# An adaLN block on eight cores: the second phase's transfers in another order

**Trace summary.** One profiled execution on the slowest core, in us unless ns is written; L12 is line 12 of the kernel. 1 busy time (PEld: TensorE's weight loads), 2 busy tenths in 40 slices (PEclk: granted clock), 3 DMA queues, 4 the chain that ended last, 5 costly groups with the idle time before them and its releaser, 6 DMA issues.

```text
span 504.6 us, 5517 instructions; the slowest of 8 cores (495.4 to 504.6 us)
## 1 busy us (share of the span) xinstructions
PE 387.8 (77%) x1820; PEld 175.5 (35%) x1856; DVE 286.2 (57%) x510; ACT 233.7 (46%) x338; POOL 76.3 (15%) x127
## 2 busy tenths in 40 slices
PE   0345759879999998998773099999999999806824
PEld 0211234435545453343321044444444444302311
DVE  3476637373157755786473046675757767623952
ACT  1632575986772336852764023666427653110300
POOL 1100325240000000001011011121212112210330
PEclk9985669989999999998998589999999999966986
DMA  8999999879999998733059927667684675896693
GB/s 186 333 346 340 333 337 311 308 260 308 327 297 318 313 321 322 147 62 44 0 227 284 316 29 129 142 107 123 112 163 85 142 146 85 166 139 54 112 140 98
DMA packets 46813, 101.13 MB, mean 200 GB/s; under 512 B 30000, under 2 KB 30016, under 8 KB 40384
## 3 DMA queue, kind: packets, MB, share of 16 engines
q1 hardware_dynamic: 40960, 79.25, 53.5%
q0 software_dynamic: 5824, 21.51, 23.7%
HBM read 70.32 MB, written 24.14 MB: 187 GB/s over the span
## 4 chain that ended last, share of the span: by engine, by line
PE 48%; DMA 26%; DVE 9%; SPq 6%; ACT 5%; issue 3%; POOL 2%; POOLq 0%; DVEq 0%
PE pb L918 15%; PE pb L894 14%; PE pb L959 9%; DMA xqT<-xqb 8%; DMA stage<-wv 7%; PE pb L946 6%; DMA rows<-gb_c 4%; SPq L439 3%; DMA silr<-c_row 2%; DMA out_tm<-xr 2%; DVE h L708 2%; DMA stage<-wmod_b 1%; SPq L358 1%; PE pb L903 1%; ACT xh L765 1%
## 5 line engine op out<-in xcount | busy, mean ns | idle before, releaser
L959 PE MATMUL pb<-fq,xqT 128*128 128x512 bf16 x253 | 65.2, 407 | 51.7 <-DMA xqT<-xqb 51.3
L946 PE MATMUL pb<-wo_s,u_s 128*128 128x512 bf16 x249 | 59.8, 383 | 3.7 <-DVE u_s L662 3.4
L918 PE MATMUL pb<-h,wq_s 128*128 128x512 bf16 x253 | 61.0, 383 | 0.3
L615 DVE SCALAR_TENSOR_TENSOR junk<-stage,silr 128x1024 f32<-128x1024 f32 x32 | 39.2, 1224 | 38.7 <-DMA stage<-wmod_b 38.0
L918 PE MATMUL pb<-h,wu_s 128*128 128x512 bf16 x251 | 60.4, 384 | 0.3
L894 PE MATMUL pb<-wv_s,h 128*128 128x512 bf16 x248 | 58.9, 387 | 0.4
L959 PEld LDWEIGHTS pb<-fq,xqT 128*128 128x128 bf16 x256 | 25.8, 103 | 87.0 <-issue 61.2
L726 DVE SCALAR_TENSOR_TENSOR h<-pb,xs,rows 128x512 f32<-128x512 f32 x32 | 23.6, 746 | 52.3 <-PE pb L959 52.3
L894 PE MATMUL pb<-wk_s,h 128*128 128x512 bf16 x203 | 48.2, 392 | 0.4 <-issue 0.2
L840 ACT ACTIVATE xq<-h,cst,rs 128x1024 f16<-128x1024 f32 x16 | 19.8, 1240 | 55.7 <-DVE rs L716 55.7
L657 DVE SCALAR_TENSOR_TENSOR q_s<-rn,pb 128x512 bf16<-128x512 f32 x32 | 21.9, 684 | 38.8 <-ACT rn L815 38.6
(11 more groups left out here) (85 smaller groups left out, 511.4 us busy)
## 6 DMA issues: line engine op xcount, KB each, us to landing
stage<-wmod_b SPq DMA_DIRECT2D x16, 1024.0 KB, 7.2
xr<-x_tm SPq DMA_DIRECT2D x24, 512.0 KB, 7.2
wa<-wmod_a SPq DMA_DIRECT2D x8, 1024.0 KB, 24.3
out_tm<-rows SPq DMA_DIRECT2D x15, 512.0 KB, 8.7
out_tm<-xr POOLq DMA_DIRECT2D x15, 512.0 KB, 7.9
out_tm<-h POOLq DMA_DIRECT2D x15, 512.0 KB, 6.2
stage<-wk SPq DMA_DIRECT2D x4, 1024.0 KB, 23.0
stage<-wv SPq DMA_DIRECT2D x4, 1024.0 KB, 22.3
```

The costliest lines, as they stand in the source:

```text
L615: t = dve.scalar_tensor_tensor(out=junk[:], in0=stage[n % SR][:, 1024 * d:1024 * d + 1024], scalar=1.0, in1=silr[:], op0=ALU.mult, op1=ALU ...
L918: t = pe.matmul(pb[BANK[s]][:], w[:, dc, 128 * ec:128 * ec + 128], h1[:, i, dc], start=(dc == 0), stop=(dc == NC - 1))
L946: t = pe.matmul(pb[BANK[s]][:], u_s[i % 2][:, dc, 128 * j:128 * j + 128], halves(wo[:, dc], hf), start=(dc == 0), stop=(dc == NC - 1))
L959: t = pe.matmul(pb[BANK[s]][:], xqT[g % 2][:, ic], halves(fq[:, ic], hf), start=(ic == 0), stop=(ic == NC - 1))
```

**Timings so far.**

| what | value |
| --- | --- |
| median of the runs | 506.25 us |
| the profiled execution | 506.25 us |
| its span on the slowest core (core 2) | 504.6 us (cores 495.4 to 504.6) |
| TensorE matmul busy | 387.8 us, 77% |
| VectorE, ScalarE, GpSimd busy | 57%, 46%, 15% |
| DMA queue of SyncE (q1), of GpSimd (q0) | 53.5% and 23.7% of 16 engines' span |
| Wf matmuls' idle time before them | 51.7 us, 51.3 of it for the transfer xqT<-xqb |
| adding x (out_tm<-xr), median to landing | 7.9 us, 15 times |
| reload or load of x (xr<-x_tm), median to landing | 7.2 us, 24 times |

**Task.**

```python
mod = (silu(c) @ wmod).reshape(8, 6, 1, 1024)
sa, ca, ga, sb, cb, gb = (mod[:, i] for i in range(6))
ga, gb = gated(ga), gated(gb)                    # sign(.) * max(|.|, 0.25)
h = layernorm(x) * (1 + ca) + sa
q, k = relu(h Wq') / 8, relu(h Wk') / 8          # 16 heads of 64
v, u = h Wv', silu(h Wu')
out = rms_norm(q @ (k' @ v)) * u                 # linear attention
x = x + ga * (out @ Wo')
h = layernorm(x) * (1 + cb) + sb
xq, xs = quantize_per_token(h)                   # integers, one scale per token
wq, ws = quantize_per_channel(weight)
x = x + gb * ((xq @ wq') * xs * ws' + bias)
```

**Change tried.** gb's trip is split: the two writes stay in "scales" ahead of slot 0, the broadcasting read goes to a step "back" at the end of slot 0. The 15 fills, which SyncE issued one after the other behind the read, become a step "fill" each: fill 0 right behind the read, fill g at the end of slot g, the last three in the tail. Each fill counts on semaphore g % 4, and addx waits for its own fill instead of for four. addx of group g moves from the end of slot g + 1 to slot g + 2, behind the first half of its Wo matmul; the reload of x for group g + 2 stands at the end of slot g (it was group g + 4), so that it waits for an addx that was issued a slot earlier. The tail is ordered anew to match.

```diff
         out += [("turn", g - 1)] if g else []
+        out += [("addx", g - 2)] if g > 1 else []
         out += x[1] + [("w", g, 1), ("norm", g)] + x[2]
...
         out += [("quant", g)]
-        out += [("addx", g - 1), ("again", g + 4)] if g else []
-    for what, g in (("w", 12), ("turn", 11), ("norm", 12), ("addx", 11), ("f", 10), ("mod2", 12), ("quant", 12), ("w", 13),
-                    ("norm", 13), ("addx", 12), ("turn", 12), ("f", 11), ("mod2", 13), ("quant", 13), ("w", 14), ("norm", 14),
-                    ("addx", 13), ("turn", 13), ("mod2", 14), ("quant", 14), ("w", 15), ("norm", 15), ("addx", 14),
-                    ("addx", 15), ("turn", 14), ("f", 12),
-                    ("mod2", 15), ("quant", 15), ("f", 13), ("turn", 15), ("f", 14), ("f", 15)):
+        out += [("back",), ("fill", 0)] if g == 0 else [("fill", g)]
+        out += [("again", g + 2)] if g > 2 else []
+    for what, g in (("w", 12), ("turn", 11), ("norm", 12), ("addx", 10), ("again", 14), ("fill", 12), ("f", 10),
+                    ("mod2", 12), ("quant", 12), ("w", 13), ("norm", 13), ("addx", 11), ("turn", 12), ("again", 15),
+                    ("fill", 13), ("fill", 14), ("f", 11), ("mod2", 13), ("quant", 13), ("w", 14), ("norm", 14),
+                    ("addx", 12), ("turn", 13), ("mod2", 14), ("quant", 14), ("w", 15), ("norm", 15), ("addx", 13),
+                    ("addx", 14), ("addx", 15), ("turn", 14), ("f", 12), ("mod2", 15), ("quant", 15), ("f", 13),
+                    ("turn", 15), ("f", 14), ("f", 15)):
...
+                elif s[0] == "back":
                     sp.wait_ge(d_spill[2], 32)
                     sp.wait_ge(s_fold, NC)
                     sp.wait_ge(s_acc, 32)
                     sp.dma_start(out=rows2[:], in_=bass.AP(d_rows[2], 0, [[0, 128], [1, 2 * D]])).then_inc(d_row[2], 16)
-                    sp.wait_ge(d_row[2], 16)
-                    for j in range(4):
-                        for g in range(4 * j, min(4 * j + 4, NG - 1)):
-                            sp.dma_start(out=bass.AP(d_out, g * 128 * D, [[D, 128], [1, D]]), in_=row_gbb
-                                         ).then_inc(d_fill[j], 16)
+                elif s[0] == "fill":
+                    g = s[1]
+                    if g == 0:
+                        sp.wait_ge(d_row[2], 16)
+                    sp.dma_start(out=bass.AP(d_out, g * 128 * D, [[D, 128], [1, D]]), in_=row_gbb
+                                 ).then_inc(d_fill[g % 4], 16)
...
                     g = s[1]
-                    if g % 4 == 0:
-                        pool.wait_ge(d_fill[g // 4], 16 * (4 if g < 12 else 3))
                     if g < NG - 1:
+                        pool.wait_ge(d_fill[g % 4], 16 * (g // 4 + 1))
                         pool.wait_ge(s_x1, NTH["w", g, 1])
```

**After the run.** The kernel now needs 5.8% less time.

The change takes the kernel from 506.25 to 477.74 us: the ratio is 0.942 (95% interval 0.9366 to 0.9474). Some executions take some per cent longer, with cores of one die or both at a lower granted clock; all ratios leave these out, and since the profiled execution after the change is one of them (cores 2 to 5 reached the second phase some 15 us late, ahead of all that the change touches), its readings are from cores 0, 1, 6 and 7.

A forecast was written before the change was run, and what follows sets the result against it. The prediction took TensorE to set the pace of the second phase, broken by two idle stretches before Wf matmuls. Its sum was 506.25 - 12 - 6 - 1 + 3, about 490 us, range 480 to 500.

The forecast's parts named there:

- the first term of the sum: Idle stretch before the first Wf matmul: of 20.42 us, 13 to 17 saved at best, 12 taken.
- the term for the clock: Low clock after the idle stretches: shorter idling spares 1 to 2 us of it, 1 in the sum.
- the tail: Group 11's transpose issued near 435 us saves about 6 us; fills 12 to 14, reloads and later adds cost 3.
- the forecast's own price: Group 0's transpose, issued near 261.2 us, lands in 8 to 10 us, from 8.66 us of the least loaded transpose.
- The strongest other way: Transfers crowd loop (DMA above 0.85) and tail, transposes there take 16 us, first gain lost: 507 us; within 2% given 0.16.

**Why the prediction was right and wrong.**

Forecast was a gain of 16 us, to 490 us, in a range of 480 to 500; measured were 28.5 us, to 477.74. The direction and the mechanism were right. The step that failed is the first term of the sum, 12 us saved in the idle stretch before the first Wf matmul (the matmul that needs a transposed activation tile): it measured 20.9 us. Of the 12.5 us by which the forecast fell short, 8.9 lie there, 1.6 in the term for the clock, 0.9 in the tail, and 1.1 outside the three stretches.

**The main cause.** Before the change, 15 fills of 512 KB stood in SyncE's queue ahead of the first activation's transpose, and TensorE idled 20.42 us before its first Wf matmul. With one fill ahead, it idles 0. That this is the cause is shown by moving the fills alone, with the adding and the reloading of x as before: 479.63 us, ratio 0.9422, against 0.942 for the whole change. The other half alone left the 20 us stretch as it was and took 498.52 us.

**The first stretch, forecast 12 us saved, at best 13 to 17.** Three things made this term too small. The largest part is the subtraction. The forecast had the transpose issued near 261.2 us, gave it 8 to 10 us, so that it lands near 270, and took 3 to 7 us of idling to be left. But TensorE began to idle at 268.8 (289.23 - 20.42), and its matmul started 0.6 us after the landing: a landing at 269 to 271 leaves 1 to 3 us, and 17 to 19 are saved, by the forecast's own price. Then it went down to 12, since reloads and the next fills share the queues; that crowding did not come, the transpose landed in 3.7 to 3.9 us on all eight cores with the next fill 1.5 us behind it (core 0). These two steps are 5 to 7 of the 8.9 us.

The price itself is the remaining 2 to 4 us. The 8.66 us were called those of the least loaded transpose. They were not: three adding transfers were under way beside that one. On the same core before the change, the two transposes just before it in the tail, and eight of the loop, landed sooner:

```profile
L446 SPq DMA_TRANSPOSE xqT<-xqb x2: 1232/1232/1232, 470.4 to 477.3; - x2
...
DMA to landing us min/median/max: 3.1/3.1/3.1
```

```profile
L446 SPq DMA_TRANSPOSE xqT<-xqb x8: 1237/1237/1252, 307.8 to 412.5; - x8
...
DMA to landing us min/median/max: 4.2/4.4/5.7
```

At any of these, a transpose issued near 261.2 us lands before 268.8, and nothing of the 20.42 us is left.

**The Trainium skill** ("DMA: Bandwidth & Descriptors", section "Queues, rings and completion order") says that each DMA engine goes round between the queues that have work for it, a packet at a time, and takes the work of one queue in its order. The traces agree as far as they go: a transpose in the fills' own queue waits behind them (10.6 to 15.8 us over the cores before the change; 18.2 to 25.9 for the first one behind a run of 15 fills, with adding transfers beside it), while one issued ahead of such a run lands in 3.1 us (3.1 to 3.3 over the cores).

**The low clock, forecast 1 to 2 us, 1 in the sum.** The loop shortened by 2.6 us, from 138.4 to 135.8: behind the idle stretch the granted clock had been 0.86 over 22 us (core 0), and is 1.00.

**The tail (the last four groups, with no q and u matmuls left beside them), forecast 6 us gained and 3 lost.** The sum was nearly right (3.9 us gained), the parts were larger both ways. The forecast counted only that group 11's transpose is issued 6 us earlier, and left its landing as it was. But with the reload of x behind it instead of ahead, it landed in 3.2 us instead of 16.6, and the 15.94 us of idling before its matmul went entirely; moving the steps of x alone took 9.5 us off the tail. Before the change a reload, the next group's transpose and three adding transfers overlapped it; after it one adding transfer was under way when it was issued. Which of them had held it is not separated. The three fills that the change puts into the tail take about 4 us back: with them moved into slots 9 to 11 the tail fell from 71.9 to 67.7 us.

**The strongest other way,** transfers crowding the loop and the tail until all was lost, did not come: the DMA share in the loop rose from 0.68 to 0.74, its transposes landed 7.2 us after their issue instead of 4.1 (medians of core 0), and TensorE still did not idle for them. A part of it comes when the fills go out in one run behind the first two transposes: the third landed 18.2 to 25.9 us after its issue, the loop took 146.1 us, and the kernel 489.98.

**Why the halves do not add.** Moving the fills alone gains 5.8%, the steps of x alone 2.1%, both 5.8%. With the fills alone the tail was short for a reason of its own: there the adding of x for group 12 had to wait for its fill, which stood behind group 11's transpose. With fill 12 sent one slot earlier and nothing else changed, that adding went out beside the transpose, the transpose itself was issued later, and the kernel took 484.47 us (0.9527). With no fill in the tail at all, the steps of x are worth 9.3 us of tail (77.0 against 67.7). Counted without that by-product (the two ratios are from two chips), the fills are worth 4.7%, and the steps of x the remaining 1.1%, with the cost of the fills in the tail already in it.

**What to carry to other kernels.**

A transfer that nobody waits for soon should not stand in the same queue ahead of one that an engine waits for: look at what a queue still has to move when the urgent transfer is issued, not only at when it is issued. Spread such bulk over the slots of the loop; here, sending it in one run behind the urgent transfers kept 3.8% of a gain of 5.8%, since the next ones came late. Price a transfer by its landing in a stretch with the neighbours that it will have, not by the nearest row, and count what is left of a wait from the moment at which the engine begins to idle.

**What the runs showed of the hardware.**

One and the same transpose (256 KB, SBUF to SBUF) took from 3.0 to 25.9 us to land. On core 0 after the change its time goes with what is under way when it is issued: 3.0 to 3.7 us with one other transfer (five cases), 6.5 to 8.6 us with two adding transfers of GpSimd's queue (nine cases, all in the loop), 16.2 us with three (the last group); group 1's, 7.7 us, had a fill, an adding transfer and a transpose. Over all eight cores the ranges are wider, 3.0 to 6.6 us with one adding transfer and 5.8 to 12.3 with two. No run changes this number alone, so it is a pattern of the traces and not a shown cause. Behind bulk in its own queue it took 15.5 us (a run of 15 fills just issued, core 2 before the change), and 25.9 us with two adding transfers coming beside such a run (core 6). In the tail before the change, group 11's took 16.6 us, with a reload, another transpose and three adding transfers overlapping it. There few bytes moved: 126 GB/s between 441 and 458 us, with the DMA engines' share at 1.22. So a high DMA share does not need a high rate, and the rate is no measure of how long a transfer will wait.
